# Products nobody reads in TensorE's gaps of the filling and of the last batch, and layer 0's maxima by one transpose and a small product

### Which function is being tuned?

```python
# --- layer 0: four heads of 64 ---
h = jnp.maximum(_layernorm(x, axis=-1), 0.0)
Wh = (h @ W).reshape(B, N, 4, 64)
e = s_src[:, :, None, :] + s_dst[:, None, :, :]      # s = Wh . a, per head
e = jnp.where(e > 0, e, 0.2 * e)
e = jnp.where(adj != 0, e, -inf)
alpha = nan_to_num(softmax(e, axis=2))
x = x + elu(einsum('bijh,bjhd->bihd', alpha, Wh))
# --- layer 1: relu(h W1 + b1), a dense attention of width 512, relu(. W2 + b2), a masked one of width 256
# --- layer 2, 3: one head of width 256, masked, elu and relu at the end
h = jnp.maximum(_layernorm(x, axis=-1), 0.0)
x = x + _Ln_gnn_ref(h, adj, ...)
return x
```

### What was edited?

- `idle`: three products of 256 columns ahead of the transposes of each of the last three weight groups, and four ahead of each of the four steps that transpose the second mask, while the kernel fills. Nobody reads them.
- `late`: in the last batch alone, 13 products of 512 columns ahead of the turns of layers 2 and 3 and six of 128 columns between their first four transposes, four of 512 ahead of `top` and six ahead of `row` of the last two attentions. Nobody reads these either, and the bank's real product overwrites them.
- Layer 0's maxima: before, four transposes of a broadcast column (128 columns each) spread the partition maxima of the four heads, VectorE takes the maximum of 128x512 and writes it to T. After, one transpose puts the four heads' maxima on four partitions, VectorE takes the maximum of 4x128, a second small product (4 columns) spreads the four numbers over all partitions, and the additions read them from PSUM. That is one more step between TensorE and VectorE for each batch.
- The score vectors' loads share the semaphores of their weights' loads, so a group's transposes wait for both.
- The order strings are new for TensorE, VectorE, ScalarE and the others, with the added steps in them (left out here).

```diff
--- before.py
+++ after.py
@@ -26,7 +26,7 @@
 
 SHARED = {
     "sx": (4,), "sq": (3, 4), "ve": (4,), "rs": (4, 3), "hn": (2, 4, 2), "hn0": (4, 2), "hT": (4, 2), "hThi": (4, 2), "hTlo": (4, 2),
-    "h": (5, 4), "raw": (5, 4), "sc": (5, 5), "TM": (5,), "E": (5, 3), "row": (8,),
+    "h": (5, 4), "raw": (5, 4), "sc": (5, 5), "TM": (5, 2), "E": (5, 3), "row": (8,),
     "P": (8, 4), "hw": (3, 4), "att": (3, 4), "den": (3, 4, 2), "hq": (2, 9), "S": (2,), "Sb": (2,),
 }
 ONCE = {
@@ -43,7 +43,7 @@
 def uses(fc):
     return (
         [("hT0", k, "hTlo", (0, k)) for k in range(2)] + [("h0", i, "raw", (0, i)) for i in range(4)]
-        + [("TM0", 0, "sc", (0, 1)), ("row", 0, "P", (0, 3))]
+        + [("TM0", 0, "sc", (0, 3)), ("row", 0, "P", (0, 3))]
         + [u for h in range(4) for u in (
             ([("row", h + 1, "P", (h + 1, 3))] if h < 3 else []) + [("att0", h, "y0", (h,))])]
         + [("hT1", k, "hTlo", (1, k)) for k in range(2)] + [("m1", i, "m1a", (i,)) for i in range(4)]
@@ -73,130 +73,131 @@
 
 TURNS = {
     "pe": (
...
@@ -309,7 +310,8 @@
         s_zero, s_whi, s_wlo0, s_wlo, s_wT, s_wTe, s_wA, s_wAl = (new_sem(n) for n in (
             "zero", "whi", "wlo0", "wlo", "wT", "wTe", "wA", "wAl"))
         s_wl = [new_sem(f"wl{n}") for n in range(7)]
-        s_al = [new_sem(f"al{n}") for n in range(7)]
+        s_al = [new_sem("al0"), None, *s_wl[2:]]
+        WL = [16, 16, 48, 16, 48, 48, 48]
         s_adj = [new_sem(f"adj{n}") for n in range(2)]
 
         def up(kind, b):
@@ -406,16 +408,23 @@
                 load_weights(e, n)
                 load_scores(e, w, n)
 
+        def idle(e, w, bk, n):
+            w.wait_ge(s_whi, 1)
+            for _ in range(n):
+                e.matmul(bk[:, 0:256], W0["hi"][:, 0, 0:128], W0["hi"][:, 0, 0:256], start=True, stop=True)
+
         def tensor_group(e, w, g):
             n, ks = GROUPS[g]
             wt = LOADS[n][0]
             ob, nq = wt["fo"] // 128, wt["nq"]
             w.wait_ge(s_id, 1)
-            w.wait_ge(s_wl[n], 16)
+            w.wait_ge(s_wl[n], WL[n])
             if g in (1, 5):
                 w.wait_ge(s_mEa, 2 if g == 1 else 4)
             elif g:
                 w.wait_ge(s_wTe, g)
+            if g > 4:
+                idle(e, w, bank[6], 3)
             for m, k in enumerate(ks):
                 for o in range(ob):
                     c = (m * ob + o) * 128
@@ -423,7 +432,7 @@
             i.then_inc(s_wT)
             yield
             w.wait_ge(s_wTe, g + 1)
-            w.wait_ge(s_al[n], 128 if n == 0 else 32)
+            w.wait_ge(s_al[n], 128 if n == 0 else WL[n])
             if g in (1, 5):
                 w.wait_ge(s_mEv, 2 if g == 1 else 4)
             elif g:
@@ -448,6 +457,8 @@
                     w.wait_ge(s_mEa, 1 + first // 2)
                 else:
                     w.wait_ge(s_mEv, 1 + first // 2)
+                if k == "gt":
+                    idle(e, w, bank[6 + j % 2], 4)
                 for b in range(NBLK):
                     i = e.transpose(bank[6 + j % 2][:, b * 128:(b + 1) * 128], mrow[k][:, b, j:N:NBLK], ident[:, :])
                 i.then_inc(s_mT)
@@ -634,6 +645,11 @@
                     w.wait_ge(*at("hTlo", b, 0, 1))
                     for _ in range(n):
                         e.matmul(bk[:, :], W0["hi"][:, 0, 0:128], hT[s]["hi"][:, 0, :], start=True, stop=True)
+            def late(bk, n, c=slice(0, 512)):
+                if b == B - 1:
+                    for _ in range(n):
+                        e.matmul(bk[:, c], W0["hi"][:, 0, 0:128], hT[s]["hi"][:, 0, c], start=True, stop=True)
+
             m, hw, hv, P, hn = sm[s], hws[s], hvs[s], R[s], hns[s]
 
             def turn(l):
@@ -641,7 +657,11 @@
                 for k in range(2):
                     w.wait_ge(*freed(b, f"hT{l}", k))
                     bk = bank_of(b, f"hT{l}", k)
+                    if l > 1 and not k:
+                        late(bk, 13)
                     for n in range(NBLK):
+                        if l > 1 and not k and n:
+                            late(bk, 6, slice(n * 128, (n + 1) * 128))
                         w.wait_ge(*(at("hn1", b, n) if l == 1 else at("hn", b, l - 2, n, 1) if l else at("hn0", b, n, 1)))
                         src = hn0(b, n) if l == 0 else hn[:, n, :]
                         i = e.transpose(bk[:, n * 128:(n + 1) * 128], src[:, k * 128:(k + 1) * 128], ident[:, :])
@@ -666,11 +686,17 @@
                 bk = bank_of(b, f"TM{l}")
                 if l == 0:
                     warm(bk, 4)
+                elif l > 2:
+                    late(bk, 4)
                 w.wait_ge(*at("sc", b, l, 0))
-                for h in range(nh):
-                    i = e.transpose(bk[:, h * 128:(h + 1) * 128], m["tm"][:, h:h + 1].broadcast_to([128, 128]),
-                                    ident[:, :])
-                i.then_inc(up("TM", b))
+                if l == 0:
+                    e.transpose(bk[0:NH, 0:128], m["tm"][:, :], ident[:, :]).then_inc(up("TM", b))
+                    yield
+                    w.wait_ge(*at("sc", b, l, 1))
+                    e.transpose(bk[:, 128:128 + NH], m["T"][0:NH, 0:1].broadcast_to([NH, 128]),
+                                ident[0:NH, 0:NH]).then_inc(up("TM", b))
+                else:
+                    e.transpose(bk[:, 0:128], m["tm"][:, 0:1].broadcast_to([128, 128]), ident[:, :]).then_inc(up("TM", b), 2)
                 yield
 
             def row(p, l, h):
@@ -678,6 +704,8 @@
                 bk = bank_of(b, "row", p)
                 if p == 0:
                     warm(bk, 14)
+                elif p > 5:
+                    late(bk, 6)
                 w.wait_ge(*at("E", b, l, 0))
                 for n in range(NBLK):
                     i = e.transpose(bk[:, n * 128:(n + 1) * 128], m["E"][:, 0, h, n:n + 1].broadcast_to([128, 128]),
@@ -886,9 +914,9 @@
                 w.wait_ge(*at("raw", b, l, 3))
                 e.tensor_reduce(m["tm"][:, 0:nh], sc[:, nh:2 * nh, :], AXX, ALU.max).then_inc(up("sc", b))
                 yield
-                w.wait_ge(*at("TM", b, l))
-                v2 = bank_of(b, f"TM{l}")[:, 0:nh * 128].rearrange("p (h n) -> p h n", h=nh)
-                e.tensor_reduce(m["T"][:, 0:nh], v2, AXX, ALU.max).then_inc(up("sc", b))
+                w.wait_ge(*at("TM", b, l, 0))
+                bk, np = bank_of(b, f"TM{l}"), 128 if nh == 1 else nh
+                e.tensor_reduce(m["T"][0:np, 0:1], bk[0:np, 0:128], AXX, ALU.max).then_inc(up("sc", b))
                 w.wait_ge(*at("sc", b, l, 1))
                 if nh == 1:
                     e.tensor_scalar(m["A"][:, 1, 0, :], raw[s][:, :, 256], m["T"][:, 0:1], 0.0, ALU.add,
@@ -897,7 +925,9 @@
                                     ALU.subtract).then_inc(up("sc", b), 2)
                     yield
                     return
-                Tb = m["T"][:, 0:nh].rearrange("p (h o) -> p h o", o=1).broadcast_to([128, nh, NBLK])
+                yield
+                w.wait_ge(*at("TM", b, l, 1))
+                Tb = bk[:, 128:128 + nh].rearrange("p (h o) -> p h o", o=1).broadcast_to([128, nh, NBLK])
                 e.tensor_tensor(m["A"][:, 1, 0:nh, :], sc[:, 0:nh, :], Tb, ALU.add).then_inc(up("sc", b))
                 e.tensor_tensor(m["A"][:, 0, 0:nh, :], sc[:, nh:2 * nh, :], Tb, ALU.subtract).then_inc(up("sc", b))
                 w.wait_ge(*at("sc", b, l, 2))
```

More of the change, by code:

```diff
@@ L80 @@
[L80 to L84, removed]
@@ new lines @@
+        "54345453453433333434544454444355344444553333444354433444343333434344644455645455456665565564465565446445454564"
+        "45444446555556555555555445556654444555465544554554444545475667556555566657666677666655665575567675665765575555"
+        "56676667666766655766557655657566555566566665655687786666677776667777887787676787666867877687768776667667667877"
+        "77688767777886666777687766777667666767697978778778788789998898897798898779778787897787777788888998888888887788"
+        "899877778887988778878877778787a899a88988889998a9999aa9999889988a889a9a899a89a889888889a999999a9a9988a9988a8899"
@@ new lines @@
+        "8a8998888998999989889aabb99999aaaa999aaaabbaaba9a9aba99b99baa9abaa9baa999a9999aabaaaabaabaa99abb9999aaa9baa99a"
+        "aa9a9999a9ca9aaaabacbababbabcccbbcbbcaacbbcbaacaabababcaabaaaaabbbbbccbbbbbbbbbaabbbccbaaaabbbacbbaabbababaaab"
+        "abadbccdbbcbbbbcccbdccccddccccbbccbbdbbcdcdbccbcddbbbbbbbcdccccccdcdcccbbdccdbbcbbcbdbccbbbbccbccccbcbbceddecc"
+        "cccddddcccddddeeddeddccdedcecccdeddcdedceddcdccccccdddedddeedddccddeeccdccddceddccdddccdcccdcdcfdddfeedddedeed"
+        "efffeefeefdfdeefedddfdededefddedddddeeeeefeeeefeeeeeddfeeefeddddeeedfeeddeedededddededgeffegefeeeefffegffffggf"
@@ new lines @@
+        "fffeeffeegeefgfgeffefggeeeeeeeffgfffgfffgfffeeffggeefeefegeffeeeeffeffffefeefgghhfffffggggfffgggghhgghggffghgf"
+        "ffhfghggfhggfhggfffgffffggghggghhgggffgghhffffgggfhggffggggfffffgfgfiggggihghghghhghiihhihihiggihhihgggighghgh"
```

(83 more changed lines are left out.)

137 lines of the change are left out of this document (24 added, 113 removed).

### Where does the old version spend its time?

One profiled execution on the slowest core, in us unless ns is written; L12 is line 12 of the kernel. 1 busy time (PEld: TensorE's weight loads), 2 busy tenths in 40 slices (PEclk: granted clock), 3 DMA queues, 4 the chain that ended last, 5 costly groups with the idle time before them and its releaser, 6 DMA issues.

```text
span 2836.5 us, 63430 instructions
## 1 busy us (share of the span) xinstructions
PE 2793.0 (98%) x23704; PEld 2492.5 (88%) x23704; DVE 2454.7 (87%) x6405; ACT 2281.5 (80%) x6079; POOL 648.3 (23%) x1051
## 2 busy tenths in 40 slices
PE   7999999999999999999999999999999999999996
PEld 7888889888998898898898888889988989888885
DVE  6898888898888988888988888988889888889875
ACT  5788878888878888888888788788788888887785
POOL 4122122221122221122221122221122211222111
PEclk9999999999999999999999999999999999999998
DMA  2000000000000000000000000000000000000000
GB/s 83 9 9 9 16 16 16 16 1 17 16 16 17 16 2 16 16 16 16 8 9 16 16 16 16 1 16 16 16 16 16 2 16 16 16 16 9 2 9 15
DMA packets 16785, 41.83 MB, mean 15 GB/s; under 512 B 5344, under 2 KB 7392, under 8 KB 16480
## 3 DMA queue, kind: packets, MB, share of 16 engines
q1 hardware_dynamic: 16480, 37.77, 3.8%
HBM read 20.99 MB, written 16.78 MB: 13 GB/s over the span
## 4 chain that ended last, share of the span: by engine, by line
PE 92%; DVE 5%; ACT 2%; issue 1%; SPq 0%; DMA 0%; POOL 0%; POOLq 0%; DVEq 0%
PE bank L597 48%; PE bank L695 23%; PE bank L729 8%; PE bank L683 4%; PE bank L647 4%; PE bank L816 1%; PE bank L671 1%; DVE R L920 1%; PE bank L767 1%; DVE Z L1015 1%; PE bank L773 1%; DVE oTlo L1021 0%; DVE R L1006 0%; PE bank L706 0%; DVE hT2lo L878 0%
## 5 line engine op out<-in xcount | busy, mean ns | idle before, releaser
L695 PE MATMUL bank<-hw,R 128*128 128x257 f32 x3072 | 722.0, 383 | 1.4 <-ACT hw L1241 1.2
L695 PEld LDWEIGHTS bank<-hw,R 128*128 128x128 f32 x3072 | 565.4, 191 | 86.9 <-issue 8.3
L1422 POOL TENSOR_TENSOR rs<-ve,mhalf 128x4 f32<-128x4 f32 x128 | 140.6, 1098 | 1830.2 <-DVE ve L863 1746.1
L920 DVE SCALAR_TENSOR_TENSOR R<-bank,E,mask_ne 128x512 f32<-128x512 f32 x640 | 452.3, 743 | 3.0 <-PE bank L683 2.2
L597 PE MATMUL bank<-wfc_hi,oThi 128*128 128x256 f32 (+1 forms) x1024 | 298.8, 292 | 0.0
L597 PE MATMUL bank<-wfc_hi,oTlo 128*128 128x256 f32 (+1 forms) x1024 | 288.5, 282 | 0.0
L597 PE MATMUL bank<-wfc_lo,oThi 128*128 128x256 f32 (+1 forms) x1024 | 288.5, 282 | 0.0
L729 PEld LDWEIGHTS bank<-hw,R 128*64 128x64 f32 x8192 | 251.0, 138 | 32.4 <-issue 29.2
L729 PE MATMUL bank<-hw,R 128*64 128x65 f32 x8192 | 269.0, 224 | 0.1
L1220 ACT ACTIVATE Z<-bank,rs 128x258 f32<-128x258 f32 (+1 forms) x384 | 176.0, 478 | 47.4 <-PE bank L597 46.5
L597 PEld LDWEIGHTS bank<-wfc_hi,oThi 128*128 128x128 f32 x1024 | 194.1, 190 | 1.0
(11 more groups left out here) (293 smaller groups left out, 8415.1 us busy)
## 6 DMA issues: line engine op xcount, KB each, us to landing
x<-in_x_dram SPq DMA_DIRECT2D x32, 512.0 KB, 3.6
out_dram<-x SPq DMA_DIRECT2D x31, 512.0 KB, 2.6
R<-in_adj_dram SPq DMA_DIRECT2D x2, 512.0 KB, 7.6
Z<-in_L_gnn_mlp_w_dram SPq DMA_DIRECT2D x2, 512.0 KB, 5.6
O<-in_L_gnn_W_fc_dram SPq DMA_DIRECT2D x1, 1024.0 KB, 7.1
out_dram<-x SPq DMA_DIRECT2D x4, 128.0 KB, 1.8
R<-in_L_gnn_W_dram SPq DMA_DIRECT2D x1, 256.0 KB, 4.0
R<-in_L_gnn_W_hand_dram SPq DMA_DIRECT2D x1, 256.0 KB, 6.6
```

Of the source, the lines that this page charges most:

```text
L695: ins = e.matmul(bk[:, 0:257], P[:, j, i * 128:(i + 1) * 128], hw[:, j, 0:257], start=(j == 0), stop=(j == NBLK - 1))
L920: e.scalar_tensor_tensor(P[:, t, :], bank_of(b, "row", p)[:, :], m["E"][:, 1, h, j:j + 1], mask[:, j, :], ALU.max, ALU.mult).then_inc(up(" ...
L1422: e.tensor_tensor(m["rs" + z][:, :], m["ve" + z][:, :], mhalf[:, :], ALU.pow).then_inc(up("rs", b), 1 if l == 1 else 3)
```

### How fast was the old version?

| what | value |
|---|---|
| median of 3 runs | 2835.07 us (2833.32 to 2835.57) |
| the profiled execution | 2838.34 us, span 2836.5 us |
| busy, share of the span | TensorE 98%, VectorE 87%, ScalarE 80%, GpSimd 23% |
| chain that ended last | TensorE 92%, VectorE 5%, ScalarE 2% |
| VectorE's second maximum (L891), one head, 128x128, x128; four heads, 128x512, x32 | shortest 271 ns, median of all 291 ns; longest 692 ns |

### What was expected?

The prediction took TensorE to bound the kernel nearly everywhere. Its terms, 9 us (layer 0's maxima), 4 us (filling) and 5 us (last batch), sum to 18 us less, so 2817 us, range 2809 to 2827.

### Did it help?

The edit hardly moved the run time (-0.28%).

The kernel after takes 2826.65 us (median of 7 runs, 2824.73 to 2828.24) against 2835.07 us before (7 runs, 2833.32 to 2837.77): ratio 0.9972, 95% interval 0.9962 to 0.9982, 8.4 us less.

What follows compares the result with a forecast made beforehand.

Steps and rivals of the forecast that it cites:

- The last batch: Layers 2 and 3 of the last batch: late products should keep two thirds of some 7 us of low clock, 5 us.
- The filling: While the kernel fills: added products hold the clock, winning 6 to 7 us and costing 3, net about 4 us.
- Layer 0's maxima: Layer 0, 32 batches: dropping three transposes each saves 11.5 us, the small product costs 2 us, net about 9 us.
- the small product is half a transpose: TensorE, layer 0: the added product of four columns costs half of one transpose, 2 us in all.
- the extra round trip is in the shadow: Layer 0: the added step back and forth between TensorE and VectorE is hidden behind the two other lanes.
- VectorE's shorter maximum: Layer 0 on VectorE: shortening the maximum, up to 692 ns before, brings nothing of its own.
- The way to the other side: Layer 0's second product ahead of ready work stalls TensorE some 0.5 us per batch: about 2843 us; chance of slower 0.04.

### Why was the prediction right and wrong?

The direction was right, and 2826.65 us lies at the very edge of the range (2809 to 2827); the size was not: 18 us were forecast, 8.4 measured (ratio 0.9972). The main cause of what was gained is the products nobody reads in the last batch: 5.1 of the 8 us. The rest came with the new order of steps, in the filling and in the last batch. The main cause of what was missed is the middle: 9 us were forecast there for layer 0's maxima, and from batch 4 to batch 31 both kernels take 2321.1 us. The profile before shows TensorE 98% busy; that invited the reading that each of its microseconds counts in full.

**The last batch, forecast 5 us: right for the products.** The forecast was that some 7 us lie in the low clock there and that products in the waits for ScalarE keep two thirds of it. Without the late products the kernel took 2832.04 us (ratio 0.9990), so they are worth 5.1 us. In that run the granted clock was 0.75 and 0.68 in the two halves of 2780 to 2820 us, and the projections of 24 products took 5.40 and 5.18 us; with them the clock was 1.00 and the same projections took 3.27 and 3.31. TensorE was 14% and 34% idle there, 6.4 us of it in waits for ScalarE.
**The filling, forecast 4 us: the size came out by luck, the cause was wrong.** The prediction held that the 25 added products keep the clock up from 56 to 69 us. Layer 0 of batch 4 is indeed reached 4.3 us earlier. But with the 25 products left out the kernel took 2824.05 us (ratio 0.9966, not told apart from 0.9972), the same batch was reached at the same time (322.3 us against 322.4), and the clock from 60 to 80 us was still 1.00 where it had been 0.77. What kept the clock up is the new order of steps, with the load semaphores that came with it (with these alone and the old maxima the clock was 1.00 there, too): TensorE's idle time around 52 to 56 us was spread wider (busy for 2.86 and 2.80 of two stretches of 4 us, where it had been for 2.19 and 4.00), and of 13.7 us at the clock of 0.50 only 3.4 were left, at another place. The order strings were read as bookkeeping for the added steps; they are a change of their own. The 25 products aren't idle in every setting: with the old maxima in the new order, traces with and without them differ by 2.0 us at batch 4.

**Layer 0's maxima, forecast 9 us: this term failed, and it is the one that missed the size.** The step was: three transposes of 0.12 us go in 32 batches, what leaves TensorE leaves the time, the small product is half a transpose, the extra round trip is in the shadow, and VectorE's shorter maximum brings nothing of its own. The new order of the steps in the middle was put at nothing. The lead grew from 4.3 us at batch 4 to 6.6 us at batch 27 and was back at 4.3 at batch 31. Three things stand in its place:

- On TensorE the new form is hardly cheaper. The small product of 4 columns was priced at 0.06 us; it keeps TensorE for 0.145 us to the next start in the median, 0.21 in the mean, more than a transpose of 128 columns at 0.11. In 22 batches the four transposes hold TensorE for 8.6 us, the one transpose and the small product for 5.9, and the products just ahead of the small one are followed 2.8 us later in all than such products are elsewhere; its weight load waits for VectorE's maximum, so the extra round trip is not wholly in the shadow. The Trainium skill, "TensorE: Matmul & The Clock Gate", section "Wait — 56ns, not 53.3ns?", has start to start not below about 25 ns however few the columns; the 145 ns here lie far above that bound, so it was no guide to the price. With all four transposes kept and only VectorE's maximum cut from 128x512 to 128x128, the kernel took 2827.4 us (ratio 0.9975), within 1 us of the whole change. One transpose and a small product in place of four transposes are worth 1 us at most by the medians, not 9, and 1 us is inside the interval.
- VectorE's maximum does matter, by its place. With the old maxima in the new order the kernel took 2837.46 us (ratio 1.0011), 11 us more than with the new ones, and 10 of these are the maximum's length, by the run just told. It takes 0.69 us over 128x512 and 0.27 over 4x128 (medians), and in the new order it stands ahead of another batch's partition maximum that TensorE's next transpose needs: TensorE waits 6.6 us there from 300 to 2600 us, against 1.1 us before and 0.4 after. The Trainium skill, "VectorE: DVE Perf Modes", section "The perf-mode tier table (the rule you actually need)", has reductions at the plain rate only; this trace agrees insofar as four times the elements take 0.69 against 0.29 us.
- The new order with the old maxima costs what the new maxima then give back. With neither the new maxima nor any added product, the new order took 2844.67 us (ratio 1.0034), 9.5 us more than before. So the balance runs: order +9.5, the added products of both ends with the old maxima -6.5 (1.0034 to 1.0011), new maxima -11 (to 0.9972), together -8. The 9.5 us are no price of the order by itself: with the new maxima and without the late products it is 3 us faster than before (0.9990). By the waits (1.1 us against 6.6) the order of before had kept the long maximum out of TensorE's way; no run shortened the maximum in the order of before, so that half is read from the traces alone.

**The way to the other side** that the prediction named, the added step ahead of ready work, is real. With the new maxima in the order of before, and the new steps simply put in, the kernel took 2867.55 us (ratio 1.0123). In the middle TensorE waits 13.2 us for the exponentials and 5.8 us for VectorE's maximum, and it is idle for 22.7 us of 2300 where it was for 2.7. The kernel after, with the same maxima in its new order, is idle for 2.6. This way was priced at 0.5 us per batch and costs about 1.1 us (35 us in 32 batches).

Open: whether some order gives the new form more in the middle wasn't tried, and one placement in the order of before doesn't show that it can't fit there. The new order and the shared semaphores of the loads were never run apart. The four numbers of the balance depend on the sequence in which the parts are put in.

### What carries over to other kernels?

When three batches share in-order engines, price a step by what stands behind it in every queue that it passes. Here 0.4 us per batch of VectorE at the wrong place (13 us in all) cost 10 us, and a small product in place of three transposes per batch on an engine 98% busy gave 1 us at most. If a change brings a new order, run the new order with the old work and the new work in the old order before crediting either. Products nobody reads paid here where TensorE waited for another engine and its next products stood on the ending chain; in the filling, where the new order had already kept the clock up, they gave nothing that can be measured.

### What was not expected of the hardware?

- A product of 4 columns on 4 partitions, alone between others, holds TensorE for 0.145 us to the next start at the full clock (median; mean 0.21 in the kernel after, where 9 of 22 take 0.28 to 0.31), longer than a transpose of 128 columns in a row of four (0.109). The start-to-start time of the product just ahead of it is about 0.1 us longer than usual too, also where no wait for another engine is recorded. What makes it so was not taken apart.
- Cutting one VectorE instruction per batch from 0.69 to 0.29 us shortened the kernel by 10 us in 32 batches, 0.3 us each: three quarters of the cut came through to a time that TensorE was said to bound.
